# Last stage of an attention and feed-forward kernel: x normalised by GpSimd instead of ScalarE

**Trace summary.** How to read it: one execution, slowest core, us unless ns; L and a number is a source line. 1 busy time by engine, 2 the same in 40 slices (tenths; PEclk the granted TensorE clock), 3 DMA queues, 4 the chain that set the end, 5 groups by cost and what they waited for, 6 DMA issues and landing times.

```text
span 2317.6 us, 34536 instructions
## 1 busy us (share of the span) xinstructions
PE 1963.1 (85%) x13752; PEld 1118.5 (48%) x13752; DVE 1601.6 (69%) x2485; ACT 1054.3 (45%) x1463; POOL 546.4 (24%) x524
## 2 busy tenths in 40 slices
PE   2589999999997499999999948999999278999997
PEld 2355566566664344444444425666666133444443
DVE  5476677667675755544445446878888669999997
ACT  2243433443333443322233324555554468778773
POOL 0122222122220000111000011222222015656665
PEclk9989999999997599999999979999999689999998
DMA  7000000000021100000000030000000100000000
GB/s 293 1 1 1 1 2 1 1 2 1 1 74 76 46 1 0 0 0 0 0 0 0 1 120 10 1 2 1 2 1 1 36 1 1 19 19 19 19 37 37
DMA packets 22278, 47.98 MB, mean 21 GB/s; under 512 B 4464, under 2 KB 4592, under 8 KB 20720
## 3 DMA queue, kind: packets, MB, share of 16 engines
q1 hardware_dynamic: 22144, 46.10, 5.4%
HBM read 37.71 MB, written 8.39 MB: 20 GB/s over the span
## 4 chain that ended last, share of the span: by engine, by line
PE 59%; DVE 26%; ACT 5%; issue 5%; POOL 3%; DMA 0%; ACTq 0%; POOLq 0%; SPq 0%; DVEq 0%
PE psum L1169 10%; PE psum L635 10%; PE psum L1155 10%; PE psum L553 9%; PE psum L603 3%; PE psum L592 3%; DVE work_mem L1731 2%; DVE w_mem L1739 2%; PE psum L576 2%; PE psum L616 2%; DVE work_mem L1722 2%; PE psum L1609 2%; PE psum L1597 2%; POOL work_mem L835 2%; PE psum L564 1%
## 5 line engine op out<-in xcount | busy, mean ns | idle before, releaser
L835 POOL TENSOR_TENSOR work_mem<-work_mem 128x616 f32<-128x616 f32 x128 | 155.8, 1217 | 681.7 <-DVE work_mem L736 681.7
L553 PE MATMUL psum<-work_mem,w_mem 128*128 128x512 f16 x1152 | 278.3, 394 | 25.7 <-DVE work_mem L773 25.7
L1597 PE MATMUL psum<-w_mem 128*128 128x512 f16 x1024 | 250.3, 392 | 39.2 <-DVE work_mem L1731 37.7
L635 PE MATMUL psum<-w_mem,work_mem 128*128 128x512 f16 x1152 | 271.1, 392 | 2.8 <-DVE work_mem L791 2.8
L699 ACT ACTIVATE work_mem<-psum 77x1024 f16<-77x1024 f32 x128 | 130.6, 1020 | 274.2 <-PE psum L603 273.8
L1169 PE MATMUL psum<-w_mem,work_mem 128*128 128x512 f16 x1024 | 232.0, 389 | 17.1 <-DVE work_mem L1230 17.1
L1155 PE MATMUL psum<-work_mem,w_mem 128*128 128x512 f16 x1024 | 241.9, 379 | 0.0
L1846 POOL TENSOR_TENSOR work_mem<-work_mem,ctxT 128x512 f32<-128x512 f32 x120 | 182.3, 1550 | 27.9 <-DVE ctxT L1772 15.0
L553 PEld LDWEIGHTS psum<-work_mem,w_mem 128*128 128x128 f16 x1152 | 114.4, 101 | 153.8 <-DVE work_mem L773 27.2
L1597 PEld LDWEIGHTS psum<-w_mem 128*128 128x128 f16 x1024 | 99.3, 100 | 169.1 <-DVE work_mem L1731 52.2
L635 PEld LDWEIGHTS psum<-w_mem,work_mem 128*128 128x128 f16 x1152 | 114.7, 101 | 135.4 <-issue 15.6
(11 more groups left out here) (247 smaller groups left out, 3490.2 us busy)
## 6 DMA issues: line engine op xcount, KB each, us to landing
x_sb<-in_x SPq DMA_DIRECT2D x8, 1024.0 KB, 14.3
out_x<-x_sb SPq DMA_DIRECT2D x8, 1024.0 KB, 4.3
w_mem<-in_w_fc SPq DMA_DIRECT2D x1, 4096.0 KB, 14.8
work_mem<-in_w_proj SPq DMA_DIRECT2D x1, 4096.0 KB, 12.5
work_mem<-in_w2T SPq DMA_DIRECT2D x4, 1024.0 KB, 10.4
work_mem<-in_L_wkv SPq DMA_DIRECT2D x1, 3072.0 KB, 14.1
w_mem<-in_w1T SPq DMA_DIRECT2D x3, 1024.0 KB, 7.0
work_mem<-in_L_wq SPq DMA_DIRECT2D x1, 2048.0 KB, 7.7
```

The source lines that it names most:

```text
L553: last = pe.matmul(psum[:, bank(p), :], wq[:, wi, k, j * P:(j + 1) * P], xT[:, xi, k, :], start=(n == 0), stop=(n == 3 * KC - 1))
L635: last = pe.matmul(psum[:, bank(p), :], oT[:, t % 2, oi, c, :], wo[:, wi, c, :], start=(n == 0), stop=(n == 3 * OC - 1))
L835: pool.tensor_tensor(e[:, g0 % 2], e[:, g0 % 2], mx[:, g0 % 2].unsqueeze(2).to_broadcast([P, 8, NKEY]), ALU.subtract).then_inc(less, 1)
L1597: last = pe.matmul(psum[:, g % FB, :], w["w1"][:, n % KC, m * P:(m + 1) * P], xT[:, b % 2, n // KC, n % KC, :], start=(n == 0), stop=(n == ...
```

**Timings so far.**

| | before |
|---|---|
| median of 3 runs | 2319.92 us (2319.48 to 2320.5) |
| profiled execution's own time | 2319.44 us |
| its span | 2317.6 us |
| mean granted TensorE clock | 0.938 of full speed |
| TensorE busy (whole span) | 1963.1 us, 85% |
| VectorE busy | 1601.6 us, 69% |
| ScalarE busy | 1054.3 us, 45% |
| GpSimd busy | 546.4 us, 24% |

**Task.**

```python
x = x + ffn(layernorm(x))

def ffn(x, w1, conv_w, conv_b, w2):
    h = bit_linear(x, w1)                 # 512 -> 2048
    h = silu(depthwise_conv1d(h) )        # 3 taps along the tokens, + conv_b
    return bit_linear(h, w2)              # 2048 -> 512

def act_quant(x):                         # of the input of each bit_linear
    scale = 127.0 / clip(max(abs(x), axis=-1), 1e-05)
    return clip(round(x * scale), -128, 127) / scale

def weight_quant(w):
    scale = 1.0 / clip(mean(abs(w)), 1e-05)
    return clip(round(w * scale), -1, 1) / scale
```

**Modification.** The seven sequences after the first have their four tiles of `xn` written by GpSimd, with one subtract-and-multiply by the mean and `rstd`, where ScalarE wrote them with an `Identity` of scale `rstd` and bias `offset`. GpSimd's two small operations that made the offset go. The steps in which the tiles are written are the same; in GpSimd's list they stand after `rstds` and ahead of the scaling of the rows of y of that step.

```diff
-            norm = Norm(sw, double=False, tiles=0, on_act=True)
+            norm = Norm(sw, double=False, tiles=0)
...
             def normalise(eng, seq, t):
 
+                norm.wait_rstd(eng, seq)
                 if seq:
                     eng.wait_ge(misc_done, START + use_at["x", seq - 1, t] + 1)
-                    eng.wait_ge(offset_steps, 2 * (seq + norm.seqs0) + 2)
-                    eng.activation(xn[:, t, :], x_sb[:, seq * NT + t, :], ACT.Identity, bias=norm.offset[:, t:t + 1],
-                                   scale=norm.rstd[:, t:t + 1]).then_inc(normed, 1)
-                    return
-                norm.wait_rstd(eng, seq)
                 eng.tensor_scalar(xn[:, t, :], x_sb[:, seq * NT + t, :], norm.mv[:, t, 0:1],
                                   norm.rstd[:, t:t + 1], ALU.subtract, ALU.mult).then_inc(normed, 1)
...
@@ scalar @@
-                    for seq, t in x_events(g, TILES):
-                        normalise(act, seq, t)
...
@@ gpsimd @@
                     for seq, _ in x_events(g, [RSTD]):
                         norm.rstds(pool, seq)
+                    for seq, t in x_events(g, TILES):
+                        normalise(pool, seq, t)
                     for b, r in rows(g, f_at):
                         if (b, r) in f_pool:
                             scale_y(b, r)
```

**Estimate beforehand.** VectorE was taken to bound the steady last stage; about 1 us a sequence times 6.5, less 1.5 us gained in the fill, adds 5 us to the time before, giving 2325 us, range 2317 to 2334.

**Effect.** Change in run time: +1.8%.

| | before | after |
|---|---|---|
| median | 2319.75 us (2319.48 to 2320.5, 4 runs) | 2361.3 us (2360.12 to 2362.22, 4 runs) |
| ratio | | 1.0178, 95% interval 1.0161 to 1.0196 |
| span of the profiled execution | 2317.6 us | 2358.2 us |
| VectorE busy, last stage | 414.5 us (1870 to 2318) | 416.8 us (1870 to 2359) |
| mean length of one normalising pass | 0.802 us (ScalarE) | 2.700 us (GpSimd) |

The change made the kernel slower by 41.5 us (1.8%).

The account below looks back on a forecast made before the run.

Parts of the forecast that it names:

- VectorE sets the pace in the steady part: Last stage, steady part: VectorE is busy 54.33 us of a 55 us stretch, more than TensorE, ScalarE or GpSimd.
- ScalarE's 3.2 us a sequence: Four operations of 0.80 us taken from ScalarE each sequence; worth nothing in steady state, as ScalarE has some 9 us of slack.
- A pass with one tensor input: Normalising one tile of 512 elements on GpSimd: estimated 0.6 to 1.2 us, against 1.55 us for its two-input pass.
- GpSimd's run: GpSimd's run of row scalings in each sequence: 2 to 4 us longer with the offset operations gone, and it has the room.
- The price is on VectorE: VectorE's two-SBUF-tensor operations and fast roundings run longer while GpSimd works: 0.5 to 1.5 us added in each sequence.
- The rounding that it had named: VectorE's short rounding, 0.68 us just after GpSimd's run, 1.44 us beside its next work; the later-ending run would overlap it.
- The fill: While the last stage fills, ScalarE is busier and VectorE now and then waits for it: 1 to 2 us gained, once.
- The other side, 2316 us: ScalarE's lighter list finishes convolution rows and silus earlier, short GpSimd passes collide little: 2316 us; chance of faster 0.12.

**Why the prediction was wrong.**

The main cause of the measured 41.5 us: the normalising pass on GpSimd takes 2.07 us undisturbed and 2.70 us in the mean, and four of them stand in the one stretch of a sequence where GpSimd's list had only about 4 us of slack. The stretch, from the addition that opens it to the rows of y that VectorE rounds last in it, went from 14.54 to 23.78 us, where VectorE needs them at 18.6. A sequence went from 52.7 to 60.4 us, nearly all of it VectorE standing idle: 4.4 us a sequence for GpSimd, 1.9 for ScalarE, 0.9 for TensorE; with a pass of 1.40 us all these waits were gone. With the same passes made for nobody, beside an unchanged ScalarE, the kernel took 2361.9 us; with the pass cut to 1.40 us it took 2326.94 us; with one of its two operations left out, at 2.06 us in the mean, 2344.4 us.

- **VectorE sets the pace in the steady part, and ScalarE's 3.2 us a sequence are worth nothing there.** Right. ScalarE's work in a sequence fell from 41.9 to 39.4 us, 2.5 us and not 3.2, and came back nowhere: with the pass of 1.40 us VectorE had no wait for ScalarE either, and the sequence was still longer than before.
- **A pass with one tensor input will take 0.6 to 1.2 us on GpSimd.** This is the step that failed; it took 2.70 us. The prediction reasoned from the two-input scaling of rows, 1.55 us in the mean with contention in it (1.29 us in the median), that one input less must be less time. Undisturbed, the pass took 2.07 us, with one operation instead of two 1.56 us, and as a multiplication of two tensors 1.04 us: the form with one tensor and scalars of each partition is the dearer one, and a second operation adds 0.5 us. VectorE does the very same instruction in 0.54 us. The Trainium skill, GPSIMD Engine Reference, section 4.1 "Engine selection", puts one-input elementwise work on GpSimd at roughly line rate; this pass is 3.8 times VectorE's, and the measurement decides.
- **GpSimd's run gets 2 to 4 us longer, and it has the room.** It got 9.2 us longer, so the waits for GpSimd, which the prediction put at nothing, became the main term. The room for 2 to 4 us was judged right: there were 4.1 us before the rows that VectorE rounds. With a pass of 1.40 us the rows came at 19.5 us, just as VectorE reached them, and no wait of VectorE on GpSimd was left.
- **The price is on VectorE, whose operations run longer beside GpSimd: about 1 us a sequence.** The loss is on VectorE, but as waiting. Its busy time in a sequence went from 52.2 to 52.5 us, over the last stage from 414.5 to 416.8 us. With a pass of 1.40 us, a little above the length it had assumed, the price was of the predicted kind: no waits, and VectorE busy 54.2 us a sequence instead of 52.2. The rounding that it had named went from 0.68 to 1.76 us; a multiplication of four elements, 0.17 to 0.97 us, it had not seen, and the measured price was 2 us, not 1. In the changed kernel the contention was paid mostly by the other side: 28 passes at 2.70 instead of 2.07 us are 17.6 us on GpSimd. The pass that started at 2037.35 us took 3.58 us, with a maximum of VectorE over two SBUF tensors running until 2038.5 us. The Trainium skill, SBUF — State Buffer, section "Who interferes with whom", says that a VectorE instruction with two SBUF inputs contends with a GpSimd instruction that reads SBUF, and that issue order decides which of the two blocks. The trace agrees in both directions: that maximum had itself started at 2036.19 us, after a row scaling of GpSimd, and took 2.27 us, where the shortest takes 1.21.
- **The fill gains 1 to 2 us.** It lost 4.8. Four passes in a row took 8.29 us on GpSimd, where ScalarE had done them in 2.93, and VectorE's maxima waited for them 4.3 us.
- **The other side, 2316 us.** Nothing of it was seen: even with the pass of 1.40 us the kernel took 2326.94 us.

The trace after, read alone, would have misled as to where the cost sits. It shows more waiting for the normalised tiles (12.8 us in five sequences) than for the scaled rows (9.2). With the tiles from ScalarE and the passes kept, the first wait went to nothing and the second to 28.4. Both are one late list.

Open is how much of the 7.7 us a sequence comes from the passes standing in one burst. With the passes and what hangs on them three to five steps later the move to GpSimd cost 2.9 us a sequence, but that schedule cost 20.2 us by itself and left VectorE idle 3.0 us a sequence before the move. Moving half of the tiles brought a wait of its own and told nothing. Nor is it shown why the form with scalars of each partition takes longer on GpSimd than the one with two tensors.

**What to carry to other kernels.**

Before moving a pass to another engine, find that very form (operation, kinds of operands, count of operations) with its duration on that engine; if no row has it, the range must hold a pass dearer than the nearest row, not only a cheaper one. Then compare the lengthened list with the first deadline behind it, not with the engine's idle time over the stage: GpSimd was busy for 33.2 of 52.7 us, and still had only 4.1 us to give where the work was put. Where one wait in a trace seems to be the cost, take its reader away: if the time stays, it was only the place where a late list was met.

**What the runs showed of the hardware.**

- GpSimd, 128x512 float32, undisturbed: subtract and multiply with two scalars of each partition 2.07 us, one multiplication with such a scalar 1.56 us. VectorE did the first in 0.54 us. Multiplying two tensors, one of them a column spread over the row, took 1.04 us on GpSimd in the median, and 1.40 us in the mean, contention included.
- On VectorE, beside GpSimd, a rounding of 128x1024 float32 went from 0.68 to 1.76 us, and an operation on 128x4 elements from 0.17 to 0.97 us.
- Two GpSimd passes in a row beside a busy VectorE took 5.10 us where two undisturbed ones take 4.1; single ones took 3.06 and 3.58 us instead of 2.07.
